# Layer 0 of a two-layer transformer block: the latent products directly behind a slot's scores

## The diff under test

In TensorE's loop the call of `pv0(n - 4)` moves from behind the transposes of the slot to directly behind the scores. No instruction is added, removed or resized, and the loops of the other engines stay as they are.

```diff
             for n in SLOTS_0:
                 if 0 <= n < UNITS0:
                     scores0(n)
+                if 0 <= n - 4 < UNITS0:
+                    pv0(n - 4)
                 if head_at0(n) is not None:
                     project0(head_at0(n))
                 if 0 <= n - 2 < UNITS0:
...
                     transposes0(n - 2)
-                if 0 <= n - 4 < UNITS0:
-                    pv0(n - 4)
                 if due(n, 8) is not None:
                     otrans0(due(n, 8))
```

## What the kernel has to compute

```python
q = _rmsnorm(hidden_states @ Wqa, q_a_ln_w) @ Wqb          # 192 latent elements, 16 heads x (128 + 64)
ckv = hidden_states @ Wkva
compressed_kv, k_pe = (ckv[..., :KV_LORA], ckv[..., KV_LORA:])
kv = _rmsnorm(compressed_kv, kv_a_ln_w) @ Wkvb
...
attn = jnp.einsum('bhqd,bhkd->bhqk', query, key) * scale
attn = jnp.where(causal, -jnp.inf, attn)
attn = jax.nn.softmax(attn.astype(jnp.float32), axis=-1).astype(query.dtype)
out = jnp.einsum('bhqk,bhkd->bhqd', attn, v)
...
x = _layernorm(x + attention0(x)); x = _layernorm(x + ffn0(x))
x = _layernorm(x + attention1(x)); x = _layernorm(x + ffn1(x))
```

## The kernel as it stood

| | |
|---|---|
| time, median of 3 runs | 1521.39 us (1519.89 to 1524.83) |
| the profiled execution, its own time | 1526.57 us |
| its span in the profile | 1524.8 us |
| PE / DVE / ACT / POOL busy, share of the span | 86% / 68% / 56% / 48% |
| PE's part in the chain that ended last | 72% |
| mean granted clock of PE, 1.00 is full speed | 0.955 |

### Profiler output for the unedited kernel

One profiled execution on the slowest core, in us unless ns is written; L12 is line 12 of the kernel. 1 busy time (PEld: TensorE's weight loads), 2 busy tenths in 40 slices (PEclk: granted clock), 3 DMA queues, 4 the chain that ended last, 5 costly groups with the idle time before them and its releaser, 6 DMA issues.

```text
span 1524.8 us, 28753 instructions
## 1 busy us (share of the span) xinstructions
PE 1317.6 (86%) x10122; PEld 1090.1 (71%) x10122; DVE 1041.1 (68%) x2002; ACT 859.7 (56%) x2293; POOL 724.4 (48%) x852
## 2 busy tenths in 40 slices
PE   5468998999999968785999999999999999968775
PEld 4446887887888854455788888878888888854443
DVE  2626666666666756664777777777777777856776
ACT  5245665665666633442666666666666666744443
POOL 0076776785877503544344434343443344333333
PEclk9669999999999989997999999999999999988999
DMA  7110210210011020001000100010000000000000
GB/s 266 37 49 15 64 43 15 63 43 15 22 40 25 9 77 1 1 0 46 1 1 1 67 1 1 2 67 1 1 2 3 20 2 1 1 1 1 14 14 28
DMA packets 14264, 40.47 MB, mean 27 GB/s; under 512 B 2992, under 2 KB 7600, under 8 KB 12976
## 3 DMA queue, kind: packets, MB, share of 16 engines
q1 hardware_dynamic: 14128, 38.69, 8.2%
HBM read 28.20 MB, written 2.10 MB: 20 GB/s over the span
## 4 chain that ended last, share of the span: by engine, by line
PE 72%; DVE 9%; issue 8%; POOL 5%; ACT 4%; DMA 1%; DVEq 0%; POOLq 0%; SPq 0%; ACTq 0%
PE ps L860 62%; PE ps L952 5%; POOL fhl L467 3%; PE ps L1061 2%; PE ps L1086 2%; PE ps L972 1%; DVE ft L643 1%; DVE bnst L598 1%; POOL rstd L454 1%; DVE y L670 1%; DVE fhf L648 1%; DMA lraw<-in_wlora 1%; DVE fxn L614 0%; ACT lora L1137 0%; DVE p L1572 0%
## 5 line engine op out<-in xcount | busy, mean ns | idle before, releaser
L1429 DVE TENSOR_TENSOR pTl<-ps,pTh 128x1024 f16<-128x1024 f32 (+3 forms) x128 | 105.4, 823 | 129.1 <-ACT pTh L1193 129.1
L780 POOL TENSOR_TENSOR swp<-swp,sinq 64x1024 f32<-64x1024 f32 x31 | 75.8, 2447 | 141.6 <-DMA swp<-qf 141.5
L860 PE MATMUL ps<-fxh,wug 128*128 128x512 f16 x256 | 104.3, 408 | 43.4 <-DVE fhf L648 38.4
L1175 ACT ACTIVATE E<-ps,negm 128x512 f32<-128x512 f32 (+3 forms) x256 | 132.4, 528 | 3.0 <-DVE negm L1423 3.0
L1250 ACT ACTIVATE E<-ps,negm 128x128 f32<-128x128 f32 (+3 forms) x256 | 132.9, 532 | 0.0
L467 POOL TENSOR_TENSOR fhl<-fhf,fhh 128x512 fp32r<-128x512 f32 x64 | 83.1, 1298 | 97.5 <-ACT fhh L556 97.5
L1193 ACT ACTIVATE pTh<-ps 128x1024 f16<-128x1024 f32 (+3 forms) x128 | 90.2, 704 | 64.3 <-PE ps L952 61.5
L1423 DVE TENSOR_REDUCE negm<-ps 128x2 f32<-128x1024 f32 (+3 forms) x128 | 104.8, 819 | 29.6 <-PE ps L860 26.7
L860 PE MATMUL ps<-mask,identb 128*128 128x128 bf16 x512 | 118.3, 231 | 0.0
L1558 DVE TENSOR_REDUCE negm<-ps 128x2 f32<-128x256 f32 (+3 forms) x128 | 105.0, 820 | 15.2 <-PE ps L860 14.9
L860 PE MATMUL ps<-kh,qh 128*128 128x256 f32 (+2 forms) x256 | 98.4, 384 | 19.1 <-issue 19.1
(11 more groups left out here) (249 smaller groups left out, 5121.0 us busy)
## 6 DMA issues: line engine op xcount, KB each, us to landing
swp<-qf SPq DMA_DIRECT2D x64, 128.0 KB, 2.3
wraw<-in_ffn SPq DMA_DIRECT2D x8, 768.0 KB, 4.6
raw<-in_w1qkv SPq DMA_DIRECT2D x4, 1024.0 KB, 4.9
rawabs<-in_ffn_abs SPq DMA_DIRECT2D x3, 1024.0 KB, 14.0
xraw<-in_xT SPq DMA_DIRECT2D x1, 2048.0 KB, 7.6
rawqn<-in_w0qn SPq DMA_DIRECT2D x4, 512.0 KB, 3.7
rawo<-in_w0o SPq DMA_DIRECT2D x4, 512.0 KB, 4.7
y<-in_x SPq DMA_DIRECT2D x1, 2048.0 KB, 12.0
```

The lines of the kernel that those rows point to most:

```text
L780: nc.gpsimd.tensor_tensor(swp[64:128, w], swp[64:128, w], sinq[64:128, :].unsqueeze(1).broadcast_to([64, 2, S]), ALU.mult).then_inc(s_rope ...
L860: return nc.tensor.matmul(o, l, rr, start=start, stop=stop)
L1175: last = nc.scalar.activation(E0[:, n % 2, j, 0:kw(i)], o[:, 0:kw(i)], ACT.Exp, bias=negm[:, n % 4, j:j + 1], accum_out=lsum[:, n % 8, j:j ...
L1429: nc.vector.tensor_tensor(pTl0[:, n % 3, :, 0:width], o[:, :, 0:width], pTh0[:, n % 3, :, 0:width], ALU.subtract).then_inc(a0.tpl, 1)
```

## Expected

The prediction took TensorE to set the pace, busy 48.97 of 50 us. It added 31 waits of 1.5 us, 46 us, less a few at group borders, giving 1565 us, with 1545 to 1580 us for 8 in 10.

## Timing with the edit

The edit cost 2.7% of the run time.

| | before | after |
|---|---|---|
| time, median | 1523.11 us (1519.89 to 1526.88) | 1563.46 us (1562.12 to 1568.01) |
| ratio to before, 95% interval | | 1.0269 [1.0235, 1.0303] |
| span of the profiled execution | 1524.8 us | 1566.2 us |
| last scaling of a bank into osb begins at | 552.50 us | 592.73 us |
| from that to the end of the span | 972.3 us | 973.5 us |

The median of the kernel before is of four runs here, the three of above and one more. The change made the kernel slower by about 40 us. The last two lines of the table say where: the attention of layer 0 ends some 40 us later, and all that comes behind it is as long as it was.

A forecast was written before the change was run, and what follows sets the result against it.

The forecast's parts named there:

- main mechanism: Every fourth slot: latent products with only the scores ahead make TensorE wait for osb, 31 x 1.5 = 46 us.
- two smaller terms that it put at nothing: Outside the bank wait: the order costs little elsewhere, and nothing makes up for the wait; neither was given a size.
- TensorE sets the pace, so an order can only lose: Where the change acts, TensorE is busy 48.97 of 50 us, so reordering can gain almost nothing; 3% chance of faster.
- The 0.65 us that the prediction read in one slot: Before the change: time from the scaling's end at 364.42 to the products' weight load at 365.07.
- The size of one wait: Every fourth slot: scores end near 363.0, TensorE waits until 364.42, some 1.4 us, with the semaphore's way about 1.5 us.
- the chain starts anew from TensorE's own transposes: Each quad: transposes, pTh, pTl, y, osb start again from TensorE, so nothing makes up for the wait of about 1.5 us.
- Elsewhere the order costs little: Even slots: a transposition or output projection still lies between a head's projection and the next scores; no size given.
- Nothing makes up for the wait: Across quads: each wait of about 1.5 us is lost in full, as the chain restarts from TensorE's transposes.
- the predicted sum before its deduction: 31 quads with a predecessor: 31 x 1.5 = 46 us, before taking off a few for idle time at group borders.

## Review

### Why the prediction was right, and where it was not

The prediction said 1565 us, from 31 waits of about 1.5 us for one PSUM bank, and 1563.46 us was measured, against 1523.11 us before. Its main mechanism was right; two smaller terms that it put at nothing were not.

**TensorE sets the pace, so an order can only lose.** It was busy 48.97 of 50 us in a stretch of layer 0's attention before and 44.99 behind the change, at full granted clock both times. Over the whole execution its busy time grew by 4.6 us only (1322.2 us instead of 1317.6). The kernel's 40 us are in the main idle time of TensorE.

**The main cause is the wait for the scaled bank.** In every fourth slot the latent products overwrite the PSUM bank that VectorE scales into osb. Before, a projection and the transposes stood ahead of them besides the scores. Away from the borders (the slots in which the weights for the next group of heads are folded) the first product then started 0.76 and 1.30 us behind the end of the scaling in turn, from these rows of the kernel before (the first scaling ended at 364.42 us):

```profile
365.18 0.19 PE L860 MATMUL ps<-ch,pTh 128*128 128x64 f16 x1
...
376.67 0.69 DVE L1437 TENSOR_TENSOR osb<-ps,rl 128x512 f32<-128x512 f32 x1
...
378.66 0.19 PE L860 MATMUL ps<-ch,pTh 128*128 128x64 f16 x1
```

Where TensorE is waiting for it, the product starts 0.15 us behind that end, so 0.6 and 1.15 us were to spare. The 0.65 us that the prediction read in one slot run to the weight load ahead of the product. With the scores alone ahead, TensorE waits for VectorE 31 times, 40.7 us by the profile, where it was 3.0 us in two places. With the old order put back in just these slots, and the new one kept in the other three quarters, the kernel took 1523.31 us beside 1524.16 us for the kernel before; with the new order in just these slots it took 1564.16 us. And when VectorE's chain to the scaling was made 0.6 us shorter, by adding to y behind the scaling instead of ahead of it, the waits fell to 22.9 us and the time to 1546.86 us; the same edit in the old order changed nothing (ratio 1.0010 [0.9991, 1.0028]).

**The size of one wait.** The prediction had 1.4 us, with the semaphore's way 1.5 us, from one slot of the trace. In the slots without a wait the products start 0.07 us behind the last matmul of the scores; where they wait they start 1.58 and 1.45 us behind it in turn, so the waits are 1.51 and 1.38 us. All 31 come to 45.8 us by these starts. The table of waits has only 40.7 us, as a matmul's modelled end covers the first part of a gap. The step that the chain starts anew from TensorE's own transposes, so that it can't catch up, held: the wait is of the same length in quad after quad.

**"Elsewhere the order costs little" missed.** The prediction put the other slots at nothing and gave a reason for the copy of a projection alone: other work still lies between a projection and the next scores. The scores got a wait that it didn't name, for the exponentials of two units back, since the transposes of every fourth slot now come later and ScalarE's chain starts from them: 6.1 us in 13 places by the table of waits, where it was 1.2 us in one. One of them in the kernel after:

```profile
303.99 0.21 ACT L1175 ACTIVATION_READ_ACCUMULATOR E<-ps,negm 128x1 f32 x1
...
304.25 0.45 PE L860 MATMUL ps<-kTh,qh 128*128 128x384 f32 x1 [0.47 <-ACT E L1175]
```

Here too the starts of the matmuls show more than the table. Where they need not wait, these scores start 0.03 us behind the last transpose; 27 of them start 0.74 and 0.35 us behind it in turn, which is 0.71 and 0.31 us of waiting, 13.7 us in all. This wait stands by itself: with the products behind the projection in every fourth slot the wait for osb was gone and the kernel still took 1540.32 us, 17 us more than the kernel before. So the 40 us are not to be had back by sparing the wait for osb in that way.

**"Nothing makes up for the wait" missed too.** Before the change the trace has 24 short gaps between a slot's scores and its projection, 11 of about 0.61 us and 13 of about 0.09 us, 8 us in all, where the projection waits for exponentials of the unit before; the products now fill that time. And a group's border gave something back: at the second one the distance of two scalings fell by 0.3 us instead of growing (the cause is open). The account in whole: away from the borders eight slots went from 27.01 to 29.96 us, 2.95 us more. The waits for the bank are 2.89 us of that and those for the exponentials 1.02 us; the filled gaps give back 0.70 us, and the remaining 0.3 us or so lies in the short distances between one block of matmuls and the next, which sum to less in the new order. This is 1.47 us for each quad, which times 31 is 46 us, the predicted sum before its deduction. From the first to the last scaling the trace has 469.45 us instead of 425.23, 44.2 us more, and the first scaling came 4.0 us earlier (123.28 us instead of 127.27), which leaves 40.2. Of those 4.0 us 1.4 lie ahead of the first scores; the rest was not followed up. The prediction's difference, 43.6 us over 1521.39 us, was 3.3 us larger than the 40.35 us measured over 1523.11 us. That the time came out within 2 us is partly luck: the kernel before measured 1.7 us longer than on the runs that the prediction had, and what the sum left out, the new wait for the exponentials (13.7 us) on one side and the gaps filled ahead of the projections (8 us), the shorter distances between blocks and the earlier start (4.0 us) on the other, mostly cancels.

### What to carry to other kernels

On an engine that works in order and sets the pace, work that stands between a use and what it waits for is slack, and moving it has two sides: look at what the moved block used to give time to, as well as at what it now stands too close to. Read the distance in the slot where the tightest dependence falls (here every fourth), and follow the chain back to where it starts; when it starts on the pacing engine itself, a missing microsecond comes again in every round. Mend such a wait with a look at all chains: with the products behind the projection in every slot 34 us of the wait for the bank went away, and the kernel still took 1578.93 us, since other waits came in their place, 18 us of them where VectorE was held up by GpSimd.

### What the runs showed of the hardware that was not expected

GpSimd held VectorE up. In the kernel with the products behind the projection in every slot, a VectorE TENSOR_SCALAR between fp32 tiles in SBUF, 0.34 us alone, took 2.52 to 2.54 us each of the four times it began within 0.02 us of the start of a GpSimd TENSOR_TENSOR of 2.38 us, and the SCALAR_TENSOR_TENSOR with two inputs in SBUF behind it, 0.48 us alone, took 2.44 to 2.45 us beside the next one. A TENSOR_REDUCE that reads PSUM ran its usual 0.41 us beside a GpSimd instruction (at 283.82 us). The Trainium skill, "SBUF — State Buffer", section "Who interferes with whom", says that a VectorE instruction in a mode with two ports, or with two SBUF inputs, contends with GpSimd for a shared pair of ports, and that "the other fully blocks"; the durations agree. That page lets the one that issues first have the ports; in one of the four cases VectorE is recorded 0.01 us ahead of GpSimd (278.88 and 278.89 us) and waited all the same, so at that distance the recorded start doesn't tell who is first.

The same collision was there before the change. At a border of head groups a TENSOR_SCALAR that makes wqf took 2.54 us at 347.91 us beside a GpSimd instruction at 347.92. And three times the TENSOR_SCALAR of 0.34 us began while a GpSimd TENSOR_TENSOR was under way; one of them:

```profile
385.08 2.40 POOL L794 TENSOR_TENSOR ql<-qf,qh 128x1024 fp32r<-128x1024 f32 x1
...
386.86 0.76 DVE L1475 TENSOR_SCALAR ftmp<-wraw,ffneg 128x256 f32<-128x256 f32 x1
```

The three took 0.76, 0.83 and 1.97 us, and each ended 0.14 to 0.16 us behind GpSimd's, as the four long ones did.

A stall of 4.4 us on TensorE was followed by the lower clock: the projection behind it ran at a granted clock of 0.50 (the stretch from 285 to 288 us of the same kernel, products behind the projection in every slot), where the waits of 1.4 to 1.5 us behind the change left the clock at 1.00 in the stretch from 300 to 350 us.
